# Causal penalties with the running sum carried in row 0 of the scores, and the choice of experts moved into the penalty stage

**Trace summary.** One profiled execution on the slowest core, in us unless ns is written; L12 is line 12 of the kernel. 1 busy time (PEld: TensorE's weight loads), 2 busy tenths in 40 slices (PEclk: granted clock), 3 DMA queues, 4 the chain that ended last, 5 costly groups with the idle time before them and its releaser, 6 DMA issues. The chain is left out here.

```text
span 851.8 us, 15923 instructions; the slowest of 8 cores (844.3 to 851.8 us)
## 1 busy us (share of the span) xinstructions
PE 693.2 (81%) x5756; PEld 448.0 (53%) x5756; DVE 520.1 (61%) x1757; ACT 423.9 (50%) x1001; POOL 88.5 (10%) x80
## 2 busy tenths in 40 slices
PE   4967798757569999999999997678699698859885
PEld 2432232213346666666666665256588556734773
DVE  4548999998985655546565563367863257335542
ACT  1039999985236565656656563042200145334542
POOL 1300000005620000000000000000000034004220
PEclk9976976757589999999999999757655589768885
DMA  3100000000000000000000000020000000021000
GB/s 89 46 26 12 13 26 25 13 0 10 1 1 10 2 11 2 10 5 7 11 1 11 1 2 2 0 82 2 4 3 2 10 21 2 0 81 30 1 1 7
DMA packets 11485, 12.40 MB, mean 15 GB/s; under 512 B 3976, under 2 KB 8848, under 8 KB 11408
## 3 DMA queue, kind: packets, MB, share of 16 engines
q1 hardware_dynamic: 11408, 11.39, 4.8%
HBM read 11.25 MB, written 0.13 MB: 13 GB/s over the span
## 5 line engine op out<-in xcount | busy, mean ns | idle before, releaser
L850 ACT ACTIVATE prob<-prob,nmax 128x256 f32<-128x256 f32 (+7 forms) x128 | 98.8, 772 | 93.7 <-DVE nmax L762 93.6
L284 ACT ACTIVATE yT<-pen,cand 128x1024 bf16<-128x1024 f32 (+1 forms) x124 | 114.2, 924 | 0.6
L762 DVE CUSTOM_DVE_ANT_0 prob<-ps,pen 128x256 f32<-128x256 f32 (+7 forms) x128 | 91.2, 753 | 33.3 <-PE ps L666 32.6
L686 PE MATMUL ps<-ident,prob 128*128 128x128 f32 x576 | 84.3, 286 | 16.9 <-ACT pT L862 16.9
L666 PE MATMUL ps<-kT,qT 64*128 64x512 f32 (+3 forms) x384 | 82.6, 544 | 8.3 <-DVE nmax L762 8.2
L702 PE MATMUL ps<-pT,v 128*64 128x128 f32 x1152 | 78.7, 282 | 12.3 <-DVE pT L774 11.1
L702 PEld LDWEIGHTS ps<-pT,v 128*64 128x64 f32 x1152 | 63.2, 139 | 46.8 <-ACT pT L862 25.0
L686 PEld LDWEIGHTS ps<-ident,prob 128*128 128x128 f32 x576 | 63.0, 143 | 37.6 <-ACT pT L862 22.6
L774 DVE COPY pT<-ps 128x128 f32<-128x128 f32 (+3 forms) x96 | 47.0, 489 | 51.8 <-PE ps L686 51.1
L310 DVE TENSOR_SCALAR_CACHE_REDUCE yT<-pen,cand 128x640 bf16<-128x640 f32 (+2 forms) x93 | 62.5, 697 | 0.4
L862 ACT ACTIVATE pT<-ps 128x512 f32<-128x512 f32 (+2 forms) x96 | 51.6, 537 | 5.9 <-PE ps L686 5.2
(11 more groups left out here) (353 smaller groups left out, 1328.7 us busy)
## 6 DMA issues: line engine op xcount, KB each, us to landing
pack<-in_packs SPq DMA_DIRECT2D x9, 256.0 KB, 2.8
wst<-in_qkv_packs SPq DMA_DIRECT2D x8, 192.0 KB, 2.3
wqkv<-in_wqkv SPq DMA_DIRECT2D x2, 768.0 KB, 6.0
srelu<-in_rope SPq DMA_DIRECT2D x2, 512.0 KB, 3.6
w<-in_w SPq DMA_DIRECT2D x2, 341.0 KB, 3.1
xp<-in_x SPq DMA_DIRECT2D x1, 512.0 KB, 4.2
wprojT<-in_wprojT SPq DMA_DIRECT2D x1, 512.0 KB
wo<-in_wo SPq DMA_DIRECT2D x2, 256.0 KB, 7.3
```

The source lines that it names most:

```text
L284: nc.scalar.activation(m.junk[:, joff(t):joff(t) + P * (t + 1)], m.pen[:, t, 0:P * (t + 1)], ACT.Sign, bias=m.candf[:, i:i + 1], scale=-1. ...
L686: ins = nc.tensor.transpose(m.ps[:, GB[g % 3], (k - k0) * P:(k - k0 + 1) * P], m.prob[:, u % 4, k * P:(k + 1) * P], m.ident[:])
L762: nc.vector.tensor_tensor_reduce(m.prob[:, u % 4, 0:w], m.psf[:, score_bank(t, h) * HALF:score_bank(t, h) * HALF + w], m.pen[:, t, 0:w], 1 ...
L850: nc.scalar.activation(m.prob[:, u % 4, 0:w], m.prob[:, u % 4, 0:w], ACT.Exp, bias=m.nmax[:, u % 4:u % 4 + 1], scale=-1.0, accum_out=m.esu ...
```

**Starting point.**

| what | value |
|---|---|
| timed runs, median | 851.13 us |
| profiled execution, its own time | 853.55 us |
| its span on the slowest core | 851.8 us |
| spans of the 8 cores | 844.3 to 851.8 us |
| granted TensorE clock, mean over a core | 0.819 to 0.844 |
| TensorE products busy | 693.2 us (81%) |
| VectorE busy | 520.1 us (61%) |
| ScalarE busy | 423.9 us (50%) |
| GpSimd busy | 88.5 us (10%) |

**Reference program.**

```python
att = jnp.einsum('bhqd,bhkd->bhqk', q, k) * (1.0 / math.sqrt(hd))
att = jnp.where(causal[None, None], att, neg_inf)
S = jnp.maximum(att[:, 0], 0.0)
keepS = (i[None, :] != 0) & (i[:, None] != i[None, :])
S = jnp.where(keepS[None], S, 0.0)
S_shifted = jnp.roll(S, 1, axis=-2).at[:, 0, :].set(0.0)
FF = jnp.cumsum(S_shifted, axis=-2)
att = att - FF[:, None]
FF_mod = jnp.where(causal[None], FF, jnp.inf)
sorted_idx = jnp.argsort(FF_mod, axis=-1)
...
logits = _l2norm(xf) @ _l2norm(gate_w).T
scores = jax.nn.sigmoid(logits)
topk_scores, topk_idx = jax.lax.top_k(scores, K)
topk_w = topk_scores / jnp.sum(topk_scores, axis=-1, keepdims=True)
combine = jnp.sum(jax.nn.one_hot(topk_idx, E, dtype=xf.dtype) * topk_w[..., None], axis=1)
```

**Modification.** In the penalty stage the queries are stored one column later (`m.qs`), so that row p of tile t holds the scores of the query one position above. The matrix `before` now also has a column 0 of all ones (`r <= c` or `c == 0`), so row 0 of each product is the sum over the whole tile, row 0 of its input included. VectorE adds that row to row 0 of the next tile's scores, which carries the sum over the tiles above; the product with `ones` and `past` is gone. Row 0 of each tile of `pen` is copied from row 0 of the scores. There are three score buffers in place of two. The relu and the wide copies to `pen` are ScalarE's, the diagonal mask is GpSimd's, and VectorE keeps the carry, the diagonal block of `pen` and the first row. The choice of experts (squares, roots, gate products, sigmoid, top 8, division) leaves the experts stage and is spread over the tiles of the penalty stage. In the experts stage the selection starts at once, and the combine copies come after ScalarE's first count.

```diff
 def penalty_stage(nc, m, loads):
-    GATE = m.ps[:, 7, 0:E0]
-    with signals(nc, "qk_done qk_ready att_done relu_ready summed past_ready pen_ready ch gate_sq gate_ss "
-                     "gate_root") as (
-            qk_done, qk_ready, att_done, relu_ready, summed, past_ready, pen_ready, chs, gate_sq, gate_ss,
-            gate_root):
+    LOGITS, GATE = m.ps[:, 7, 2 * P:2 * P + NT * E0], m.ps[:, 7, 3 * P:3 * P + E0]
+    SROW = [m.srelu[:, 0, :], m.srelu[:, 1, :], m.past[:]]
+    with signals(nc, "q_done k_done qk_ready zeroed att_done relu_ready masked carried summed copied diag_ready "
+                     "pen_ready ch sq_ready gate_ss roots gate_ready logits_ready scored scores_ready") as (
+            q_done, k_done, qk_ready, zeroed, att_done, relu_ready, masked, carried, summed, copied, diag_ready,
+            pen_ready, chs, sq_ready, gate_ss, roots, gate_ready, logits_ready, scored, scores_ready):
         with nc.Block() as block:
             block.sync(loads)
-            @block.scalar
-            def _(act):
-                nc.scalar.activation(m.gate_sq, m.gateT[:], ACT.Square).then_inc(gate_sq, 1)
-                act.wait_ge(gate_ss, 1)
-                nc.scalar.activation(m.gate_sq, GATE, ACT.Sqrt).then_inc(gate_root, 1)
+            def pen_bank(t):
+                return (4 + 2 * (t % 2)) * HALF
+            def carried_by(t):
+                return t + 1 + max(0, t - 3)
+            def copied_by(t):
+                return t + max(0, t - 4)
             @block.gpsimd
             def _(pool):
-                nc.gpsimd.memset(m.past[:], 0.0).then_inc(past_ready, 1)
-                for t in range(NT - 1):
...
+                nc.gpsimd.memset(m.qs[0:HD0, 0:1], 0.0).then_inc(zeroed, 1)
+                for buf in SROW:
+                    nc.gpsimd.memset(buf, 0.0).then_inc(zeroed, 1)
+                for t in range(NT):
+                    c = slice(0, P - 1) if t == 0 else slice(t * P - 1, t * P + P - 1)
+                    pool.wait_ge(relu_ready, t + 1)
+                    nc.gpsimd.tensor_tensor(SROW[t % 3][:, c], SROW[t % 3][:, c], m.below[:, (t == 0):P],
+                                            ALU.mult).then_inc(masked, 1)
             @block.tensor
             def _(pe):
-                for j in range(2):
+                for j, done in ((0, q_done), (1, k_done)):
                     for half in range(2):
                         nc.tensor.matmul(m.ps[:, 2 * j + half, :], m.wst[:, j * P:(j + 1) * P],
-                                         m.xnT[:, half * HALF:(half + 1) * HALF], start=True,
-                                         stop=True).then_inc(qk_done, 1)
-                pe.wait_ge(gate_sq, 1)
+                                         m.xnT[:, half * HALF:(half + 1) * HALF], start=True, stop=True).then_inc(done, 1)
+                pe.wait_ge(sq_ready, 1)
                 nc.tensor.matmul(GATE, m.ones[:], m.gate_sq, start=True, stop=True).then_inc(gate_ss, 1)
-                pe.wait_ge(qk_ready, 4)
-                pe.wait_ge(gate_root, 1)
                 def att(t):
                     w = P * (t + 1)
...
                     for a in range(0, w, HALF):
                         b = min(w, a + HALF)
                         ins = nc.tensor.matmul(m.ps[:, 2 * (t % 2) + a // HALF, 0:b - a],
-                                               m.qT[0:HD0, t * P:(t + 1) * P], m.kT[0:HD0, a:b], start=True, stop=True)
+                                               m.qs[0:HD0, t * P:(t + 1) * P], m.kT[0:HD0, a:b], start=True, stop=True)
                     ins.then_inc(att_done, 1)
+                def logits(t):
+                    nc.tensor.matmul(LOGITS[:, t * E0:(t + 1) * E0], m.xnT[:, t * P:(t + 1) * P],
+                                     m.gateT[:, 0:E0], start=True, stop=True).then_inc(logits_ready, 1)
+                pe.wait_ge(zeroed, 1)
+                pe.wait_ge(qk_ready, 4)
                 att(0)
+                att(1)
+                pe.wait_ge(gate_ready, 1)
                 for t in range(NT):
                     w = P * (t + 1)
-                    if t + 1 < NT:
-                        att(t + 1)
-                    pe.wait_ge(relu_ready, t + 1)
-                    pe.wait_ge(past_ready, t + 1)
+                    if t < 4:
+                        logits(2 * t)
+                        logits(2 * t + 1)
+                    pe.wait_ge(masked, t + 1)
+                    if t >= 1:
+                        pe.wait_ge(carried, carried_by(t - 1))
                     if t >= 2:
-                        pe.wait_ge(pen_ready, t - 1)
+                        pe.wait_ge(copied, copied_by(t - 2))
+                        pe.wait_ge(diag_ready, t - 1)
+                    if t == 5:
+                        pe.wait_ge(scored, 1)
                     for a in range(0, w, HALF):
                         b = min(w, a + HALF)
-                        bank = 4 + 2 * (t % 2) + a // HALF
-                        nc.tensor.matmul(m.ps[:, bank, 0:b - a], m.before[:], m.srelu[:, t % 2, a:b],
-                                         start=True, stop=False)
-                        ins = nc.tensor.matmul(m.ps[:, bank, 0:b - a], m.ones[:], m.past[:, a:b],
-                                               start=False, stop=True)
+                        ins = nc.tensor.matmul(m.ps[:, 4 + 2 * (t % 2) + a // HALF, 0:b - a], m.before[:],
+                                               SROW[t % 3][:, a:b], start=True, stop=True)
                     ins.then_inc(summed, 1)
+                    if t + 2 < NT:
+                        att(t + 2)
+            @block.scalar
+            def _(act):
+                nc.scalar.activation(m.gate_sq, m.gateT[:], ACT.Square).then_inc(sq_ready, 1)
+                for t in range(NT):
+                    nc.scalar.activation(m.silu[:, t // 4, (t % 4) * P:(t % 4 + 1) * P], m.xn[:, t, :], ACT.Square,
+                                         accum_out=m.rs8[:, t:t + 1]).then_inc(sq_ready, 1)
+                act.wait_ge(sq_ready, NT + 1)
+                nc.scalar.activation(m.rs8[:], m.rs8[:], ACT.Sqrt).then_inc(roots, 1)
+                act.wait_ge(gate_ss, 1)
+                nc.scalar.activation(m.gate_sq, GATE, ACT.Sqrt).then_inc(roots, 1)
+                def relu(t):
+                    act.wait_ge(att_done, t + 1)
+                    act.wait_ge(zeroed, min(t, 2) + 2)
+                    if t >= 3:
+                        act.wait_ge(summed, t - 2)
+                        act.wait_ge(pen_ready, t - 2)
+                    o = 2 * (t % 2) * HALF
+                    w = P * (t + 1)
+                    nc.scalar.activation(SROW[t % 3][:, 1:w - 1], m.psf[:, o + 1:o + w - 1], ACT.Relu,
+                                         scale=-1.0).then_inc(relu_ready, 1)
+                def copy(t):
+                    act.wait_ge(summed, t + 1)
+                    o = pen_bank(t)
+                    if t > 4:
+                        nc.scalar.activation(m.pen[:, t, HALF:t * P], m.psf[:, o + HALF:o + t * P],
+                                             ACT.Copy).then_inc(copied, 1)
+                    if t < 4:
+                        act.wait_ge(diag_ready, t + 1)
+                    elif t + 1 < NT:
+                        act.wait_ge(carried, carried_by(t) - 1)
+                    c = min(HALF, t * P)
+                    nc.scalar.activation(m.pen[:, t, 0:c], m.psf[:, o:o + c], ACT.Copy).then_inc(copied, 1)
+                relu(0)
+                relu(1)
+                for t in range(NT):
+                    if t:
+                        copy(t)
+                    if t + 2 < NT:
+                        relu(t + 2)
+                    if t == 3:
+                        act.wait_ge(scored, 1)
+                        nc.scalar.activation(m.score[:, :, 0:E0], m.score[:, :, 0:E0], ACT.Sigmoid).then_inc(scores_ready, 1)
             @block.vector
             def _(dve):
                 for half in range(2):
-                    dve.wait_ge(qk_done, half + 1)
-                    nc.vector.tensor_scalar(m.qT[0:HD0, half * HALF:(half + 1) * HALF], m.ps[0:HD0, half, :],
+                    dve.wait_ge(q_done, half + 1)
+                    nc.vector.tensor_scalar(m.qs[0:HD0, 1 + half * HALF:1 + (half + 1) * HALF], m.ps[0:HD0, half, :],
                                             m.qkvb[0:HD0, 0:1], -1.0 / 8, ALU.add, ALU.mult).then_inc(qk_ready, 1)
                 for half in range(2):
-                    dve.wait_ge(qk_done, half + 3)
+                    dve.wait_ge(k_done, half + 1)
                     nc.vector.tensor_scalar(m.kT[:, half * HALF:(half + 1) * HALF], m.ps[:, 2 + half, :],
                                             m.qkvb[:, 1:2], None, ALU.add).then_inc(qk_ready, 1)
                 ch = Chain(dve, chs)
-                def relu(t):
-                    w = P * (t + 1)
...
+                dve.wait_ge(roots, 2)
```

(128 more changed lines are left out.)

1 line of the change is left out of this document (removed).

**After the run.** Change in run time: -0.54%.

The changed kernel takes 849.02 us (median of 20 runs), the kernel before 852.9 us in the runs made beside it. The ratio of the two is 0.9946, with a 95% interval from 0.9924 to 0.9968: by that ratio some 4.6 us gained (the two medians are 3.9 us apart). Forecast were 11.5 us and a time between 836 and 844.

The account below looks back on a forecast made before the run. Bounds were the penalty stage's tile-by-tile waits, with TensorE nearly always busy at full clock, and ScalarE's late start of the selection. Gains of 3.5 and 8 us summed to 11.5 us: 839.6 us, between 836 and 844.

Parts of the forecast that it names:

- the early start of the selection: Experts stage: ScalarE, almost never idle in the selection, starts counting earlier, which moves the selection's end; 8 us gained.
- GpSimd's addition: Penalty stage: GpSimd's add of each tile to the running sum, 2.07 us for the last tile, leaves the path.
- the clock: Penalty stage: TensorE was taken as busy 31.13 of 34.70 us at full granted clock.
- half of the stage's wide products: Penalty stage: half of TensorE's wide products were said to be those with ones.
- the penalty change: Penalty stage: last product's end at about 44.5 us in place of 49.0, with a longer tail; net 3.5 us gained.
- moving the choice of experts: Experts stage: of 10.0 us before the first count about 0.5 stay and 1.5 slip behind it; 8 us gained.
- The eight gate products: Penalty stage: they come in as added TensorE work of 3.5 us.
- The row addition: Penalty stage, VectorE: adding row 0 takes up to 1.4 us for 896 columns in two pieces.
- The last sum: Penalty stage: the last product was estimated to end at about 44.5 us in place of 49.0.
- the tail: End of the penalty stage: grows from 1.3 to about 2.4 us, for two single-row copies.
- The way to a loss that the prediction named: VectorE serialises the last five tiles by 4 us each, eating both gains: 854 us; chance of slower 0.02.
- 7.7 us of products saved: Penalty stage: dropping the products with ones saves about 7.7 us of TensorE's issue over 36 column blocks.

**Why the prediction missed.**

**The direction and the work on the path were right.** The prediction said that the early start of the selection moves its end, and that the product with ones and GpSimd's addition leave the path. On core 4, the core of the page before, the first count came 16.06 us earlier (60.97 to 44.91 us), and the end of the selection 16.0 us earlier (192.91 to 176.91).

**The step that failed is the clock.** The prediction took from the profile before that TensorE ran at full granted clock in the penalty stage, and summed all its terms at that clock, while it took out half of the wide sum products. A loss of clock was put at nothing, without a reason. That is the main cause of the miss. With the change two of eight cores fell to half clock (0.50, 1.2 GHz) between 22 and 24 us. They ended the stage at 60.1 and 53.7 us, the other six at 44.4 to 44.7. At half clock TensorE is the limit again: on the slow core it was busy 24.00 of 24.00 us from 24 to 48 us. Its selection ended at 192.50 us, against about 177.0 on the cores that kept the clock, and its span was 847.6 us against 829.8 on the core beside it. The time is that of the slowest of eight cores, so one core that falls takes most of the gain from all. Without a fall the number would have come out about right: the slowest of the six other cores had a span of 835.6 us, and with the 1.8 us by which this execution's time (849.39 us) lies above its longest span that makes an estimated 837.4 us, inside the 836 to 844 forecast.

**Two readings behind that step were wrong as well.** The prediction calls half of the stage's wide products those with ones. It is a third (24 of 72 product instructions on core 4: scores, sums and ones have 24 each), and half of the sum products. And the 1.00 of the clock column from 13.3 us on is not full rate all through. On core 4 the weight loads took 0.34 us until about 16.9 us and 0.19 us after, so the stage began at half rate, and the old trace already had the clock changing within it.

**That less work lets the clock fall is shown from both sides.** Leaving only the products with ones out of tiles 0 to 3 of the old kernel made two of eight cores fall at the same place (stage end 59.3 and 59.7 us; 48.1 to 50.5 on the others), where none had in the trace. Over all executions compared, 19 of its 72 core spans were 850 us or more, against 12 of 120 of the old kernel beside it (a long span does not by itself tell where the clock was lost). Adding useless products brought the clock and the time back: zero products beside the sums of tiles 0 to 3 left one core of eight fallen and took 841.98 us, and four wide products ahead of and between the first tiles left none fallen in the traced execution and took 842.66 us, 838.39 in that execution, in place of 849.02. With these fillings 6 of 56 core spans were 840 us or more, against 47 of 144 with the change as it is. The narrow gate products are not needed for the fall: the old kernel, thinned, has none of the eight in this stage, and with the choice of experts taken out of the changed stage four cores fell. They are not harmless either. With all eight moved to the fourth tile one core fell at 22.8 us, in the first tiles too, and two more at 27.9 and 29.0 us, at the end of the eight. What counts about the work is not shown: leaving out a product also moves what follows it in time, and the busy share does not tell the cases apart. From 20 to 24 us the old kernel was busy 2.96 to 3.58 of 4.00 us on its cores and kept the clock on all of them, and seven of the eight cores of the changed kernel were busier than that (3.66 to 4.00), one of the two that fell among them. The Trainium skill, "TensorE: Matmul & The Clock Gate", section "What's actually happening", says that the throttled state is the default and that activity releases it; by that rule, taking work out of a stretch can slow what is left, and these runs agree: 2 of 8 cores at 0.50 without the products, 0 of 8 with them.

**Which core falls goes largely with when it first reached full rate.** The weight loads show that moment: 0.34 us each before it, 0.19 us after. In one execution of one program it lay up to 2.8 us apart on the eight cores (16.4 to 19.2 us in the old kernel, 16.7 to 19.5 in the changed one). In the four traced kernels that lack the products with ones and have no filling, 8 of the 10 cores that reached full rate at 18.4 us or later fell before 24 us, and 1 of the 22 earlier ones. In the old kernel and in the one with four wide products 6 cores were as late, and none fell. The one early core that fell is a core of the changed kernel, at full rate from 16.7 us, and why it fell stays open. "TensorE: Matmul & The Clock Gate" of the Trainium skill, section "What's actually happening", says too that the gate's window runs on its own and does not start with the kernel. The scatter of the rise between cores agrees, and no run here tests that it is the reason.

**The terms, at full clock, were too small for the penalty stage and close for the rest.** Forecast were 3.5 us for the penalty change and 8 for moving the choice of experts. With the penalty change alone, cores at full clock ended the selection at 183.6 to 184.2 us, about 9.5 us earlier than before (192.4 to 194.7), and the choice moved as well gave about 7 more (177.0). The sizes behind the first term were off. The eight gate products were priced at 3.5 us from a stretch of the old profile where the granted clock was 0.51; at full clock a pair of them takes 0.45 us between its neighbours, 1.8 in all. The row addition took 1.14 us at its widest, not 1.4. The last sum ended at 41.74 us, not 44.5, and the tail was 1.9 us, not 2.4. The old kernel also had half clock in its last tile on some cores (0.84 on average from 42 to 48 us on one), which core 4 did not have; so a part of the 9.5 us is clock won back on those cores.

**The way to a loss that the prediction named did not happen.** VectorE was to serialise the last tiles by 4 us each. Ahead of the last sum on core 4 VectorE had only the row addition of 1.14 us on the path (38.54 us, the sum at 39.78), and the top-8 work found room beside TensorE's products.

**What to carry to other kernels.**

TensorE work that looks removable may be what holds the clock: before dropping products from a stretch, look at the granted clock of every core there and price the fall, here 9 to 16 us of stage time on a core that falls, against an estimated 7.7 us of products saved. With eight cores read all eight, as the slowest decides; the profile of one core at full clock says little of the time. A duration is only worth taking together with its clock, and where TensorE's work thins out ahead of a dense stretch, a few wide products placed in its waits can be cheaper than the fall: four of them cost 1 to 3 us of stage end and gained about 6 us in the median. And 1.00 in a clock column is worth a check against the weight loads, at the start of a stage above all: here it stood beside loads that took 0.34 us in place of 0.19.

**What the runs showed of the hardware that was not expected.**

- Cores of one execution part by a factor of two in TensorE's clock for 30 us with the same program: core 0 of the changed kernel was at 0.50 from 23 to 53 us, core 1 at 1.00 up to 42 us.
- The fall happens while TensorE is counted as busy 1.00 of each microsecond (core 0, 22 to 24 us; core 3, 20 to 24 us), if after a wait of about a microsecond ahead of the first scores. The busy share of the rows gave no warning: the six cores that kept the clock show 3.66 to 4.00 busy of 4.00 us there, the two that fell 3.19 and 4.00. All eight cores of the kernel before, with 2.96 to 3.58, kept it.
- Once fallen, a core that is busy without a gap stays at half clock for long: 24.00 of 24.00 us busy at 0.50 on core 0, from 24 to 48 us. The other fallen core was back at about 44 us, after 18.00 of 18.00 us busy at 0.50 from 24 to 42 us. With the zero products the one fallen core was back at 1.00 within the stage (0.80 on average from 30 to 36 us). What makes the difference was not tried.
- A single product with ones, 128 columns wide, is all that was missing in the thinned old kernel when the clock fell at about 22.5 and 22.7 us on its two cores.
- Adding work made a kernel faster: 849.02 us without, 841.98 and 842.66 us with useless products.
